# A decoder layer on one core: transfers of attention rows reordered and halved, one product moved to VectorE, a weight split moved up

## What was changed

Four places change. Group 1's key rows are read back in SyncE's step 16, which is behind the reading of group 0's query rows, and no longer in step 12, ahead of it. Each group's query rows are read in two DMAs, heads 0 to 7 and heads 8 to 15, each with a semaphore; TensorE waits for the second only ahead of the third of the eight cross-score tiles of a group. GpSimd makes the low part of the first half of the value weights in step 0, ahead of its first normalisation of `EX`, and no longer behind it. The down product of expert stage 30 (the last but one) is scaled and added to `Z` by VectorE from PSUM; ScalarE and GpSimd leave it out.

```diff
@@ SyncE @@
-                sp.dma_start(QP[0:KROWS, g % 2, :, :],
-                             q_rows[g].rearrange("i j (d h) q -> (i j d) h q", h=H)).then_inc(q_in[g], 16)
+                for came, hs in ((q_in, slice(0, H // 2)), (q_in2, slice(H // 2, H))):
+                    sp.dma_start(QP[0:KROWS, g % 2, hs, :],
+                                 q_rows[g].rearrange("i j (d h) q -> (i j d) h q", h=H)[:, hs, :]).then_inc(came[g], 16)
...
-                    if (10 + 2 * g if g < 2 else UG * g + 11) == n:
+                    if (10, 16, 27, 35)[g] == n:
                         keys_in(g)
@@ GpSimd @@
                     token_rstd(1, slice(GB, 2 * GB))
-                if n == 1:
                     values_low(0)
...
-                if 0 <= f < LAST:
+                if 0 <= f < LAST - 1:
@@ VectorE @@
                         last_bank = shared("dn", LAST), shared("dn", NF)
+                        dve.wait_ge(s["dn_full"], LAST)
+                        dve.wait_ge(s["y_acc"], LAST - 1)
+                        for half, b in enumerate(bs):
+                            ins = v.scalar_tensor_tensor(Z[:, b, :], shared("dn", LAST - 1)[:, half * D:(half + 1) * D],
+                                                         WT[:, grp, half, E - 2:E - 1], Z[:, b, :], ALU.mult, ALU.add)
+                        link(ins)
                         for half, b in enumerate(bs):
                             dve.wait_ge(s["dn_full"], NF + half)
-                            if half == 0:
-                                dve.wait_ge(s["y_acc"], LAST)
@@ TensorE @@
                 if x % UG == 0:
                     pe.wait_ge(k_in[grp], 16 * (1 + GB))
                     pe.wait_ge(q_in[grp], 16)
+                elif x % UG == UB // 2:
+                    pe.wait_ge(q_in2[grp], 16)
```

More of the change, by code:

```diff
@@ L316, in decoder_layer @@
         q_in = [sem(f"q_in{g}") for g in range(NG)]
+        q_in2 = [sem(f"q_in2{g}") for g in range(NG)]
         k_out = [sem(f"k_out{g}") for g in range(NG)]
```

## The program it belongs to

```python
# self-attention: 16 heads of 64
q, k, v = (xn @ Wq), (xn @ Wk), (xn @ Wv)          # xn = layernorm(x) * gamma + beta
x = layernorm(x + softmax(q k^T / 8) v @ Wo)
# cross-attention with the context: 16 heads of 8, no projections
logits = einsum('bhqd,bhkd->bhqk', Q * 8 ** -0.5, Kh) + b
logits = logits + MASK_VALUE * (1.0 - valid)[:, None, None, :]
x = layernorm(x + softmax(logits) Vh)
# 8 experts, top 2 by the router, computed densely
for e in range(E):
    y = (silu(flat @ gate_w[e].T) * (flat @ up_w[e].T)) @ down_w[e].T
    out = out + w_e[:, None] * y
x = layernorm(x + out)
```

## The kernel as it stood

| | us |
|---|---|
| median of 3 runs | 240.16 (238.88 to 240.39) |
| profiled execution, its own time | 239.21 |
| span of the profiled execution | 237.4 |
| PE busy | 221.6 (93%) |
| DVE busy | 179.6 (76%) |
| ACT busy | 136.1 (57%) |
| POOL busy | 109.3 (46%) |

### Profiler output for the unedited kernel

The page is one execution under the profiler, slowest core; times in us unless marked ns, Lnnn a source line. Parts: engine busy times, 40 slices in busy tenths (PEclk is TensorE's granted clock), DMA queues, the critical chain, the costliest instruction groups (busy, mean ns, idle before and its releaser), DMA issues.

```text
span 237.4 us, 6462 instructions
## 1 busy us (share of the span) xinstructions
PE 221.6 (93%) x2360; PEld 204.7 (86%) x2360; DVE 179.6 (76%) x472; ACT 136.1 (57%) x467; POOL 109.3 (46%) x160
## 2 busy tenths in 40 slices
PE   8789989999999999899879999999999999999991
PEld 7678889898989888889769898999999899999990
DVE  2488777788767995577985898966999548959864
ACT  3478675667675667983656334376545664544540
POOL 2466589565964476152554022632153312522433
PEclk9999999999999999999999999999999999999997
DMA  5996030438640006021033040330000000000000
GB/s 154 330 421 248 0 104 3 114 76 260 159 137 3 0 18 176 17 59 47 1 98 103 7 106 0 105 104 3 0 4 24 5 3 0 23 3 0 11 15 23
DMA packets 17704, 17.61 MB, mean 74 GB/s; under 512 B 3262, under 2 KB 16072, under 8 KB 16712
## 3 DMA queue, kind: packets, MB, share of 16 engines
q1 hardware_dynamic: 16808, 16.66, 23.2%
q10 hardware_dynamic: 864, 0.53, 1.0%
HBM read 11.69 MB, written 5.25 MB: 71 GB/s over the span
## 4 chain that ended last, share of the span: by engine, by line
PE 60%; DVE 19%; ACT 6%; DMA 6%; issue 5%; SPq 2%; POOL 1%; POOLq 0%; ACTq 0%; DVEq 0%
PE bank L1280 10%; PE bank L1037 7%; PE bank L1038 6%; PE bank L1039 6%; PE bank L1043 6%; PE bank L1087 5%; PE bank L1113 4%; ACT EX L655 4%; PE bank L1126 4%; DVE NMX L851 3%; PE bank L1180 3%; PE bank L1254 2%; DMA QP<-q_rows 2%; DVE NMX L829 2%; PE bank L1168 2%
## 5 line engine op out<-in xcount | busy, mean ns | idle before, releaser
L655 ACT ACTIVATE EX<-bank,NMX 128x128 f32<-128x128 f32 x128 | 45.8, 370 | 35.6 <-DVE NMX L851 35.6
L520 POOL TENSOR_TENSOR EX<-EX,RCP 128x512 f32<-128x512 f32 x32 | 33.4, 1043 | 28.5 <-DVE RCP L958 28.4
L633 ACT ACTIVATE SG<-bank 128x512 f32<-128x512 f32 x32 | 19.1, 598 | 33.5 <-PE bank L1039 33.5
L1280 PE MATMUL bank<-WD,HT 128*128 128x128 f32 x256 | 34.7, 278 | 0.3 <-DVE HT L905 0.3
L877 DVE SCALAR_TENSOR_TENSOR SG<-SG,bank 128x512 f32<-128x512 f32 x32 | 21.8, 682 | 14.6 <-ACT SG L633 14.5
L531 POOL TENSOR_TENSOR Z<-WY,Z 128x256 f32<-128x256 f32 x27 | 19.7, 731 | 28.1 <-ACT WY L648 28.1
L1280 PEld LDWEIGHTS bank<-WD,HT 128*128 128x128 f32 x256 | 31.2, 192 | 1.0 <-issue 0.9
L912 DVE COPY PTs<-bank 128x512 f32<-128x512 f32 x32 | 22.0, 687 | 11.1 <-PE bank L1043 11.1
L655 ACT ACTIVATION_READ_ACCUMULATOR EX<-bank,NMX 128x1 f32 x128 | 26.5, 207 | 0.0
L829 DVE TENSOR_REDUCE NMX<-bank 128x4 f32<-128x512 f32 x32 | 21.8, 681 | 1.9 <-PE bank L1168 1.9
L851 DVE TENSOR_REDUCE NMX<-bank 128x4 f32<-128x512 f32 x32 | 21.3, 665 | 1.3 <-PE bank L1087 1.3
(11 more groups left out here) (166 smaller groups left out, 593.5 us busy)
## 6 DMA issues: line engine op xcount, KB each, us to landing
k_rows<-KT SPq DMA_DIRECT2D x12, 192.0 KB, 4.0
KP<-k_rows SPq DMA_DIRECT2D x4, 576.0 KB
q_rows<-QT SPq DMA_DIRECT2D x12, 192.0 KB, 2.4
QP<-q_rows SPq DMA_DIRECT2D x4, 576.0 KB
RAWG<-in_L_ffn_gate_w SPq DMA_DIRECT2D x1, 1024.0 KB, 8.6
RAWU<-in_L_ffn_up_w SPq DMA_DIRECT2D x1, 1024.0 KB, 10.6
WD<-in_L_ffn_down_w SPq DMA_DIRECT2D x1, 1024.0 KB, 10.0
WV<-in_L_attn_Wv SPq DMA_DIRECT2D x1, 512.0 KB, 7.4
```

The lines of the kernel that those rows point to most:

```text
L520: g.tensor_tensor(e, e, RCP[:, n % 4, :, None].broadcast_to([P, HU, P]), ALU.mult).then_inc(s["p_norm"], 1)
L655: ins = a.activation(EX[:, n % 3, j * P:(j + 1) * P], bank[S_BANK[n % 3]][:, j * P:(j + 1) * P], ACT.Exp, bias=NMX[:, n % 4, j:j + 1], acc ...
L1280: ins = mm(to[:, h2 * D:(h2 + 1) * D], HT[:, f % 2, i, h2 * P:(h2 + 1) * P], WD[:, e, i, :], start=i == 0, stop=i == 1)
```

## Expected

TensorE was taken to bound the kernel through the middle and most of the end, busy 221.6 of 237.4 us. Terms 0.45 + 0.1 + 0.3 = 0.85 us took 240.16 to 239.3 us, range 238.1 to 240.3.

## Measured

Run time went down by 0.74%.

| | before | after |
|---|---|---|
| median, 22 runs each, us | 240.44 (238.45 to 242.45) | 238.09 (237.52 to 239.72) |
| ratio after to before | | 0.9926, 95% interval 0.9902 to 0.9949 |
| profiled execution: its own time, span, us | 239.21, 237.4 | 239.72, 237.9 |
| mean granted clock of TensorE in it | 0.994 | 0.988 |

A forecast was written before the change was run, and what follows sets the result against it.

The forecast's parts named there:

- Up to 0.6 us at group 1, of which 0.45 is kept.: Group 1's first cross scores: the first half of query rows lands earlier, removing up to 0.6 us; 0.45 us counted.
- TensorE shows no such wait for the other groups.: First cross scores of groups other than 1: TensorE has no wait for query rows, so no gain was counted.
- The key rows: I count zero.: Group 1's key rows issued later on SyncE: nothing waited for them or for group 0's queries; zero gain.
- The value parts: most of the 0.5 us turns into a longer wait; 0.1 us.: TensorE's 0.5 us wait for value parts mostly becomes a longer wait for ScalarE's exponentials; 0.1 us gained.
- The end: 0.3 us.: Kernel's end: without ScalarE's scaling and GpSimd's add, VectorE starts the final product at about 232.03, not 232.32; 0.3 us.
- The other side: Late normalisation holds first transposes; key rows delay group 0's cross scores a microsecond or two: 241.2 us, no chance given.

## Afterwards

### Why the prediction was right in direction and half in size

**Outcome and main cause.** The forecast was 0.85 us shorter (0.35%); measured were 1.8 us (0.74%, interval 0.5 to 1.0%). The median after, 238.09 us, lies at the lower edge of the forecast's range of 238.1 to 240.3 us. That range stood around a time worked out from a median of 240.16 us in three runs; the 22 runs of before have 240.44. The main cause is the reading of the query rows in two halves, which takes TensorE's waits ahead of the first cross scores of groups 0 and 1 away. Alone it made the kernel before 1.02 us shorter (0.73 to 1.31) in the runs at full clock, those in which TensorE's mean granted clock was 0.994 or more. With the other three parts in and the query rows read whole the median span was 236.7 us; with the halves in and the key rows back in their old place it was 235.95, on the same chip, where the kernel before took 237.1 (all at full clock).

**"Up to 0.6 us at group 1, of which 0.45 is kept."** The mechanism was right: the first half lands in time and the transfer left the chain. The term was mis-sized. The step from the matmuls ahead to the first scores went from 1.23 us (95.46 to 96.69) to 0.45 (95.57 to 96.02), which is 0.78 us. The 0.63 us printed as idle runs only from the modelled end of the last matmul, while the next one could have started before that end. The forecast kept only 0.45 us of it because VectorE and ScalarE had slack there; all of it was kept. From a row maximum of VectorE ahead of these scores to one far behind them it took 27.79 us before (92.92 to 120.71) and 27.02 after (93.03 to 120.05), 0.77 less. The first half lands at least 1.1 us sooner than the whole: the whole transfer took 5.25 us, and with the halves alone in the kernel the scores started 4.12 us after the issue of the first half. The Trainium skill, in "Perfetto Trace Analysis", section "Tensor Engine Instruction (MATMUL, LD_WEIGHTS)", says of matmul records that the time "is a model, not a measurement", since the end is estimated. This case's trace agrees: batches overlap, one starting 0.49 us after a start whose record lasts 0.66.

**"TensorE shows no such wait for the other groups."** This step failed. Group 0 had a wait of 0.27 us: between the starts of the transposes and of its first cross scores it was 0.76 us before and 0.49 after. Where nothing waits the two records overlap by 0.17 us, so only 0.10 us of idle was left between them (68.12 to 68.22), and the matmul row has no note; the wait stood as 0.30 us of idle on the weight loads, named "issue". At the row maxima behind it 0.18 us was gained. The size of this wait is not steady: in the kernel with the value parts alone moved, which changes nothing about the query rows, it was 0.49 us and was in part printed, and in the kernel with the last but one down product alone moved to VectorE it was 0.04 us (67.46 to 67.99 from start to start). In all five profiled executions with halves or with moved key rows it was nothing.

**"The key rows: I count zero."** Nearly right for the change as a whole, but the reason given, that nothing waited for group 0's queries, was wrong. Moved alone, the key rows let group 0's query rows be issued at 61.09 us in place of 62.60, as the way of those rows out to DRAM no longer ran beside the key rows (SyncE could go on 2.0 us after its last issue for them, and 3.4 us before), and group 0 did not wait. In the recorded execution the scores of group 1 came only 0.05 us earlier all the same, since their rows were issued at 91.34 us as before (91.31), and they waited 0.80 us and no longer 0.63. With the halves in, neither group waited with the key rows in their old place, and the median spans were 235.95 us without the move and 236.0 with it. That the move took group 0's wait away rests on two executions with it and the rows whole, against three without (0.27, 0.49 and 0.04 us). How much the move is worth alone stays open: the ratio says nothing (0.9992, 0.9956 to 1.0028), six runs at full clock say 0.61 us (0.22 to 1.00). Whether the key rows delayed the query rows by their place in the queue or by sharing its bandwidth was not tried.

**"The value parts: most of the 0.5 us turns into a longer wait; 0.1 us."** The mechanism was right, and the rest of 0.1 us was nothing. The wait for the values went and the next score matmuls waited 0.73 us for the exponentials and not 0.26. They start 8.03 us behind VectorE's first row maximum, where before it was 8.02, and alone the change made no gain.

**"The end: 0.3 us."** The mechanism was right and the term was a third too small. From the last gated product to the final one it is 1.36 us and was 1.81, so 0.45. The forecast had the final product start 0.77 us after VectorE came free (231.26 to 232.03), with two products of 0.35 us one after the other; the two took 0.61 us together and began before the recorded end of the product ahead (232.15 us against 231.47 + 0.76 = 232.23), so that the final one, at 232.83, started 0.60 us after it. In its time alone this part can't be told from nothing (0.27 us shorter, from 0.34 longer to 0.88 shorter), but the step is 1.36 or 1.37 us in all four profiles of kernels that have it, and 1.80 or 1.81 in the four of kernels that do not.

**The sum.** 0.77 + 0.18 + 0.45 + 0 = 1.40 us by the two profiles, where the forecast had 0.45 + 0 + 0.3 + 0.1. At full clock the spans of after were 1.1 us (0.8 to 1.4) below those of before on one chip and 1.5 us (1.3 to 1.7) on another, with the chips of after not on record. The rest up to 1.8 us is within the interval. Part of it may be the clock: 7 of 22 runs had a reduced clock after and 26 of 58 before. At 1.6 us for such a run after and about 1.85 before, an estimate from these shares is 0.3 us, but the shares are too close to tell them apart, and whether the change bears on them is open.

**The other side**, that the late normalisation and the moved key rows cost a microsecond or two, did not come: the later first normalisation held the first transposes by some 0.2 us (0.33 us from the last value matmul's start to theirs, where it was 0.12), which the following wait for the exponentials took in, and the key rows, issued at 65.18 us, came behind group 0's queries at 61.44 rather than beside them.

### What to carry to other kernels

Read a wait of TensorE from start to start, against the same pair of batches at a place or in a run where nothing waits. The idle figure on a matmul row understates the wait by the overlap of the records (0.63 shown for 0.78), and the shorter wait here (0.27) showed only on the weight loads, as "issue". Look at the same wait in more than one execution, since it was 0.04, 0.27 and 0.49 us in three that had no reason to differ. When a transfer gates work that uses it piece by piece, split it and wait for the first piece: that was worth about 1 us here, at the price of one more issue of 0.4 us on an idle queue. Before removing two causes of the same wait, ask whether one removal makes the other worthless, as it did with the key rows.

### What the runs showed of the hardware

In 7 of 22 executions of the kernel after the mean clock of TensorE was lower, at a cost of 1.6 us. In its profile the clock is at the lower level, 1.2 GHz, for some 3.5 us between 123 and 127 us, and the work from 120.05 to 135.07 us, which holds this stretch, took 15.02 us, where before it took 13.39 at 2.4 GHz throughout. Three profiles of other kernels of this study have such a stretch between 123 and 128 us. Just before it TensorE had three idle pieces of 0.6, 0.6 and 1.0 us within some 6 us, and the same three in executions that kept the full clock, so they do not settle which executions drop. The Trainium skill, in "TensorE: Matmul & The Clock Gate", section "What's actually happening", calls the number of matmuls that run at the lower clock at a kernel's start "run-variable". Here a stretch in the middle of the kernel is: it is there in some executions of one program and not in others. It is a difference nearly as large as the whole effect of this change, so two single profiles can't be compared by their spans: here the faster kernel's was the longer, 237.9 against 237.4 us.
